# Projections whose fifth product takes half of TensorE's rows, two at a time

### What is the reference?

```python
h = patches @ W_tok + b_tok; h = concat([cls_tok, h])
x = layernorm(h)
q, k, v = x @ W_Q + b_Q, x @ W_K + b_K, x @ W_V + b_V      # 192 -> 12 x 64 each
p = softmax(causal(q @ k.T / 8)); h = h + (p @ v) @ W_O + b_O
x = layernorm(h)
top2 = renormalised two largest of softmax(x @ gate_w + gate_b)
h = h + sum over the two experts of weight * (gelu(x @ w1[e] + b1[e]) @ w2[e] + b2[e])
```

### What was edited?

The fifth product of two outputs (queries and keys of a chunk, or the two halves of the values) is made one behind the other, the first on rows 0 to 63 of the array, the second on rows 64 to 127, each into a bank of its own. For this the low parts of the weights and the high parts of the tokens stand in both halves of the partitions. Queries and keys of a chunk now go to two banks, 0 and 1 or 2 and 3. The bias rows are gone: the biases of queries and keys are added by ScalarE as it takes them out of PSUM, in two instructions per chunk, and the bias of the values goes through the output weights once (`bo_job`) into the output bias. The first loads are cut in two and spread over two queues, with 5 warming products in the place of 11, and pad rows are sent in groups of 2, 3 and 3 with row fetches between them.

```diff
+            def qk_banks(i, c):
+                return (2, 3) if c % 2 and not (i == 1 and c < 3) else (0, 1)
...
-                sp.dma_start(wtok[:, :, :], tok_wt[:, :, :]).then_inc(ld_tokw, 16)
-                load_x(0)
+                sp.dma_start(xin[0][:, 0:KH0, :], xt[0, :, 0:KH0, :]).then_inc(head_x, 16)
+                sp.dma_start(xin[0][:, KH0:KF, :], xt[0, :, KH0:KF, :]).then_inc(x_in[0], 16)
...
+                act.dma_start(wtok[:, 0:KH0, :], tok_wt[:, 0:KH0, :]).then_inc(head_w, 16)
+                act.dma_start(wtok[:, KH0:KF, :], tok_wt[:, KH0:KF, :]).then_inc(ld_tokw, 16)
...
                 next_rows(5)
+                next_rows(6)
                 sp.wait_ge(tables, 2)
-                pad_rows(0, E // 2)
-                next_rows(6)
-                pad_rows(E // 2, E)
-                for t in range(7, NEARLY):
+                pad_rows(0, 2)
+                next_rows(7)
+                pad_rows(2, 5)
+                next_rows(8)
+                pad_rows(5, E)
+                for t in range(9, NEARLY):
                     next_rows(t)
...
-                pool.memset(xparts[D1:P, :, XH1, :], 1.0).then_inc(const_pool, 1)
...
                 def qk_evac(i, c):
                     act.wait_ge(qk_full, i * HC + c + 1)
-                    nc.scalar.copy(qk[:, c, :, :].rearrange("p a t -> p (a t)"), bank[c % 2][:, 0:2 * W2T]).then_inc(qk_out, 1)
+                    for n, b in enumerate(qk_banks(i, c)):
+                        nc.scalar.activation(qk[:, c, n, :], bank[b][:, 0:W2T], ACT.Identity,
+                                             bias=bcol[:, n * HC + c:n * HC + c + 1]).then_inc(qk_out, 1)
...
                     sub_max(t1)
                     if i == 0:
                         dve.wait_ge(ld_bo, 16)
+                        dve.wait_ge(bo_full, 1)
+                        nc.vector.tensor_tensor(bo[:, :], bank[7][0:TT, 0:D], bo[:, :], ALU.add).then_inc(bo_done, 1)
+                        dve.wait_ge(bo_done, 1)
                         residual(0)
...
-                STEPS = ((WHI, XHI, P), (WLO, XHI, P), (WHI, XLO, P), (WHH, XHL, P), (WL1, XH1, D1 + 2))
+                STEPS = ((WHI, XHI), (WLO, XHI), (WHI, XLO), (WHH, XHL))
+                HALVES = (slice(0, D1), slice(D1, P))
                 def qk_proj(i, c):
-                    if c >= 2:
-                        pe.wait_ge(qk_out, i * HC + c - 1)
+                    banks = qk_banks(i, c)
+                    if banks[0] == 2:
+                        if i >= 1:
+                            pe.wait_ge(sub_done, 2 * i)
+                        if c >= 3 and qk_banks(i, c - 2) == banks:
+                            pe.wait_ge(qk_out, 2 * (i * HC + c - 1))
+                    elif c >= 1:
+                        before = c - 1 if qk_banks(i, c - 1) == banks else c - 2
+                        pe.wait_ge(qk_out, 2 * (i * HC + before + 1))
                     elif i >= 1:
-                        pe.wait_ge(v_out, 4 * (i - 1) + c + 1)
-                    b = c % 2
+                        pe.wait_ge(v_out, 4 * (i - 1) + 2)
+                    cols = [slice(n * HD + c * P, n * HD + (c + 1) * P) for n in range(2)]
                     for n in range(2):
-                        cols = slice(n * HD + c * P, n * HD + (c + 1) * P)
-                        for m, (w, x, rows) in enumerate(STEPS):
-                            last = mm(bank[b][:, n * W2T:(n + 1) * W2T], wpq[0:rows, w, cols], xp[0:rows, i, x, :],
-                                      start=(m == 0), stop=(m == len(STEPS) - 1))
+                        for m, (w, x) in enumerate(STEPS):
+                            mm(bank[banks[n]][:, 0:W2T], wpq[:, w, cols[n]], xp[:, i, x, :], start=(m == 0), stop=False)
+                    for n, rows in enumerate(HALVES):
+                        last = mm(bank[banks[n]][:, 0:W2T], wpq[rows, WL1, cols[n]], xp[rows, i, XH1, :], start=False, stop=True)
                     last.then_inc(qk_full, 1)
...
+                def bo_job():
+                    pe.wait_ge(bvrep_done, 1)
+                    pe.wait_ge(ld_wo, 16)
+                    pe.wait_ge(xt_low, NT)
+                    for c in range(HC):
+                        last = mm(bank[7][0:TT, 0:D], zt[0][:, c, :], wo[:, c, :], start=(c == 0), stop=(c == HC - 1))
+                    last.then_inc(bo_full, 1)
...
-                for n in range(11):
+                for n in range(5):
                     mm(bank[3][0:TT, 0:D], zeros[:, 0:TT], zeros[:, :], start=True, stop=True)
...
                     for c in range(2 if i >= 1 else 3, HC):
                         qk_proj(i + 1, c)
+                    if i == 0:
+                        bo_job()
```

More of the change, by code:

```diff
@@ L55, in vit_tower_kernel @@
     acc = out
-    bqkv_split = nc.dram_tensor("bqkv_split", [2, 3 * HD], fp32).ap()
     b1_split = nc.dram_tensor("b1_split", [2, E * F], fp32).ap()
@@ L93, in vit_tower_kernel @@
         res = [resid[0:TT, t * D:(t + 1) * D] for t in range(NT)]
-        BT = NT - 3 * HD // D
-        brow = resid[D1:D1 + 2, BT * D:NT * D]
-        assert 3 * HD == (NT - BT) * D and HD % D == 0
         w1a = w1as[:, 0:EF].rearrange("p (e f) -> p e f", e=E)
@@ L106, in vit_tower_kernel @@
         w1bs = sb("w1bs", [P, 2 * EF])
-        NX = 4
+        NX, KH0 = 4, 2
         XE = KF * W2T
@@ L124, in vit_tower_kernel @@
         at += TT
[L125 to L129, removed]
+        iotai = wb[:, at:at + E].bitcast(i32)
+        at += E
+        idtabi = wb[:, at:at + NT].bitcast(i32)
+        at += NT
         assert at <= 2 * EF
@@ L133, in vit_tower_kernel @@
         w1bh = w1bs[:, :].bitcast(fp32r)[:, EF:2 * EF]
+        bcol = sb("bcol", [P, 3 * HC])
         wo = sb("wo", [P, HC, D])
@@ L166, in vit_tower_kernel @@
             rsa = [sbb(f"rsa{j}", [TT, 1]) for j in range(2)]
-            iotai = sbb("iotai", [P, E], i32)
-            idtabi = sbb("idtabi", [P, NT], i32)
             with nc.sbuf_tensor("qk", [P, HC, 2, W2T], fp32) as qk:
@@ L247, in vit_tower_kernel @@
             ld_wtop, ld_wlow, ld_wo = semb("ld_wtop"), semb("ld_wlow"), semb("ld_wo")
-            ld_bqkv, bhl_done, bhl_w, bhl_in = semb("ld_bqkv"), semb("bhl_done"), semb("bhl_w"), semb("bhl_in")
+            ld_bcol, bvrep_done, bo_full, bo_done = semb("ld_bcol"), semb("bvrep_done"), semb("bo_full"), semb("bo_done")
             ld_b1, b1_ready, b1_w, b1_in = semb("ld_b1"), semb("b1_ready"), semb("b1_w"), semb("b1_in")
@@ L253, in vit_tower_kernel @@
             iotas, pads, pad_w, pad_w2 = semb("iotas"), semb("pads"), semb("pad_w"), semb("pad_w2")
-            whi_done, wlo_done, wbias = semb("whi_done"), semb("wlo_done"), semb("wbias")
-            x_in = [semb(f"x_in{n}") for n in range(NX)]
+            whi_done, wlo_done = semb("whi_done"), semb("wlo_done")
+            head_x, head_w, x_in = semb("head_x"), semb("head_w"), [semb(f"x_in{n}") for n in range(NX)]
             mva_done, rsa_done, mvb_done, rsb_done = semb("mva_done"), semb("rsa_done"), semb("mvb_done"), semb("rsb_done")
@@ L318, in store_h2 @@
                     sp.dma_start(acc[t * TT:t * TT + rows, :], h2[t % 2][0:rows, :]).then_inc(acc_w[t % 2], 16)
-                sp.dma_start(wtok[:, :, :], tok_wt[:, :, :]).then_inc(ld_tokw, 16)
-                load_x(0)
+                sp.dma_start(xin[0][:, 0:KH0, :], xt[0, :, 0:KH0, :]).then_inc(head_x, 16)
+                sp.dma_start(xin[0][:, KH0:KF, :], xt[0, :, KH0:KF, :]).then_inc(x_in[0], 16)
                 sp.dma_start(rowb, row_bias[:, :]).then_inc(ld_rowb, 16)
                 sp.dma_start(ident[:, :], ident_in[:, :]).then_inc(ld_ident, 16)
-                sp.dma_start(braw, b_qkv.rearrange("(p k) -> p k", p=96)).then_inc(ld_bqkv, 16)
                 load_x(1)
+                sp.dma_start(bcol[:, :], b_qkv[:, :]).then_inc(ld_bcol, 16)
                 load_x(2)
@@ L334, in _ @@
                             sp.dma_start(wlow[r * D1:(r + 1) * D1, :], w_qkv[P:D, :]).then_inc(ld_wlow, 16)
-                        sp.wait_ge(bhl_done, 1)
-                        for m in range(2):
-                            sp.dma_start(bqkv_split[m, :].rearrange("(p k) -> p k", p=96), bhl[:, m, :]).then_inc(bhl_w, 16)
                     if n == NX + 1:
-                        sp.wait_ge(bhl_w, 32)
-                        sp.dma_start(brow, bqkv_split[:, :]).then_inc(bhl_in, 16)
                         sp.dma_start(bo[:, :], bo_rows[:, :]).then_inc(ld_bo, 16)
@@ L357, in _ @@
                 sp.wait_ge(h_done, NT)
-                sp.wait_ge(wbias, 3)
                 sp.wait_ge(wlo_done, 12)
@@ L449, in send_rows @@
                             bounds_check=(E + 1) * REGION - 1, oob_is_err=True).then_inc(scat[p], 16)
-                pool.memset(xparts[D1:P, :, XH1, :], 1.0).then_inc(const_pool, 1)
-                pool.wait_ge(const_pool, 1)
-                pool.memset(mhalf[:, :], -0.5).then_inc(const_pool, 1)
+                pool.memset(mhalf[:, :], -0.5).then_inc(const_pool, 2)
```

(80 more changed lines are left out.)

### What did one profiled run look like?

How to read it: one execution, slowest core, us unless ns; L and a number is a source line. 1 busy time by engine, 2 the same in 40 slices (tenths; PEclk the granted TensorE clock), 3 DMA queues, 4 the chain that set the end, 5 groups by cost and what they waited for, 6 DMA issues and landing times.

```text
span 558.9 us, 13176 instructions
## 1 busy us (share of the span) xinstructions
PE 535.2 (96%) x4367; PEld 514.9 (92%) x4368; DVE 373.8 (67%) x1108; ACT 244.7 (44%) x555; POOL 181.6 (32%) x210
## 2 busy tenths in 40 slices
PE   9999999999999999999999999599999999999991
PEld 9989989999999999999999888499999999999991
DVE  3895788678888878778797975365545554555440
ACT  1453355646556554556455563123333333333330
POOL 6332100141414325141423426623333333333332
PEclk9999999999999999999999999989999999999997
DMA  8871047010101011240107412523322222223221
GB/s 325 203 285 68 1 90 150 8 32 12 33 7 34 16 25 34 86 184 8 33 12 254 165 27 52 96 37 49 45 38 47 44 43 42 42 42 43 43 34 16
DMA packets 26510, 39.17 MB, mean 70 GB/s; under 512 B 7740, under 2 KB 23130, under 8 KB 25690
## 3 DMA queue, kind: packets, MB, share of 16 engines
q1 hardware_dynamic: 14206, 25.72, 15.7%
q0 software_dynamic: 11968, 8.09, 10.7%
q10 hardware_dynamic: 288, 4.72, 2.3%
HBM read 27.55 MB, written 10.88 MB: 69 GB/s over the span
## 4 chain that ended last, share of the span: by engine, by line
PE 51%; DMA 19%; DVE 13%; issue 8%; POOL 3%; ACT 2%; SPq 1%; POOLq 1%; DVEq 0%
DMA out<-yout,idx 18%; PE bank L1167 9%; PE bank L1143 7%; PE bank L1261 5%; PE bank L1340 4%; PE bank L1183 4%; PE bank L1246 4%; PE bank L1202 3%; PE bank L1234 3%; DVE rinv L820 2%; POOL queue L446 2%; DVE pr L823 2%; DVE mx L788 1%; ACT pr L570 1%; PE bank L1325 1%
## 5 line engine op out<-in xcount | busy, mean ns | idle before, releaser
L494 POOL DMA_INDIRECT out<-yout,idx x44 | 68.1, 1548 | 128.7 <-issue 86.4
L1340 PE MATMUL bank<-w2s,hidt 128*128 x528 | 94.4, 329 | 1.3 <-ACT hidt L616 0.8
L1340 PEld LDWEIGHTS bank<-w2s,hidt 128*128 128x128 f32 x528 | 88.4, 192 | 2.0 <-issue 1.9
L446 POOL DMA_INDIRECT queue<-xr,sli x44 | 63.2, 1436 | 65.7 <-issue 63.8
L1167 PE MATMUL bank<-xpar,wpq 128*128 128x222 f32 (+1 forms) x660 | 82.9, 279 | 0.4 <-issue 0.2
L1167 PEld LDWEIGHTS bank<-xpar,wpq 128*128 128x128 f32 (+1 forms) x660 | 76.7, 191 | 1.9 <-ACT qk L560 0.5
L987 DVE TENSOR_TENSOR ysum<-bank,b2s 128x192 f32<-128x192 f32 x44 | 15.7, 357 | 82.0 <-PE bank L1340 81.8
L611 ACT ACTIVATE hid<-bank 128x384 f32<-128x384 f32 x88 | 38.4, 488 | 71.2 <-PE bank L1319 71.2
L560 ACT COPY qk<-bank 128x444 f32<-128x444 f32 x66 | 35.0, 530 | 49.3 <-PE bank L1167 49.1
L621 ACT ACTIVATE yout<-ysum,xq 128x192 f32<-128x192 f32 x44 | 20.1, 456 | 76.9 <-DVE ysum L987 76.9
L1261 PE MATMUL bank<-wo,zt 128*111 128x192 f32 x264 | 46.6, 326 | 0.8 <-ACT zt L580 0.8
(11 more groups left out here) (195 smaller groups left out, 1036.1 us busy)
## 6 DMA issues: line engine op xcount, KB each, us to landing
wb<-in_xt SPq DMA_DIRECT2D x11, 666.0 KB, 6.1
xq<-queue SPq DMA_DIRECT2D x44, 97.0 KB, 1.9
w1bs<-in_w SPq DMA_DIRECT2D x2, 1536.0 KB, 14.9
w1as<-in_w SPq DMA_DIRECT2D x1, 3072.0 KB, 10.6
w2s<-in_w ACTq DMA_DIRECT2D x1, 2880.0 KB, 10.5
out<-h SPq DMA_DIRECT2D x21, 83.2 KB
w2s<-in_w ACTq DMA_DIRECT2D x1, 1728.0 KB, 6.4
wb<-in_w_qkv SPq DMA_DIRECT2D x1, 1152.0 KB, 9.9
```

Of the source, the lines that this page charges most:

```text
L446: nc.gpsimd.indirect_dma_start(out=queue[:, :], out_offset=bass.IndirectOffsetOnAxis(sli[p][0:rows, c:c + 1], 0), in_=xr[p][0:rows, j, k, ...
L494: nc.gpsimd.indirect_dma_start(out=acc[:, :], out_offset=bass.IndirectOffsetOnAxis(idx[u][:, :], 0), in_=yout[u][:, :], in_offset=None, bo ...
L1340: last = mm(bank[y_bank(t)][:, 0:D], hidt[:, k, :], w2_f[:, bass.ds(e * (KH * D) + k * D, D)], start=(k == 0), stop=(k == KH - 1))
```

### What were the times without the change?

| what | value |
|---|---|
| median of 3 runs | 560.08 us (559.08 to 563.94) |
| profiled execution, its own time | 560.86 us |
| its span | 558.9 us |
| TensorE matmul (PE), busy | 535.2 us (96%) |
| VectorE (DVE), busy | 373.8 us (67%) |
| ScalarE (ACT), busy | 244.7 us (44%) |
| GpSimd (POOL), busy | 181.6 us (32%) |
| query and key projections, 660 matmuls (L1167) | 82.9 us |
| value projections, 220 matmuls (L1183) | 43.9 us |

### What did the forecast say?

It took TensorE, which never waits through the attention pairs, as the bound. Nine pairs +20 us, first pair +3, start -3, row fetch -4 made +16, giving 576 us, range 564 to 588.

### What happened to the run time?

New time over old: 1.0986, so slower.

The kernel became slower: a median of 616.05 us (613.08 to 619.38) against 560.27 us (559.08 to 563.94), a ratio of 1.0986 with a 95% interval of 1.0949 to 1.1024. The forecast of 576 us had the direction, but 40 of the 56 us are missing in it, and the time lies outside its range. Of all the executions told of here, one of the four of the last experiment (609.15 us) counts as slow; without it that kernel's median is 604.12 us.

A forecast was written before the change was run, and what follows sets the result against it.

The forecast's parts named there:

- pairs of half-row products save time: In the query, key and value products, pairing the fifth products saves about 0.9 us per pair of tiles, 10 over eleven.
- the hole costs its idle time alone: In every pair from the second on, TensorE idles 3 us; less the shorter projections, nine pairs grow by 20 us.
- That chunk 1 has to wait for the subtraction: In pairs from the second on, chunk 1 waits for VectorE to subtract the score maxima: a 3 us hole in TensorE.
- 1.5 to 3 us: Growth of each of nine pairs from the hole, with the shorter projections taken off; 20 us over the nine.
- 0.9 of gain: Saving from shorter projections with paired fifth products, about 0.9 us per pair of tiles.
- the 20 of the sum: Growth of nine attention pairs by the hole, with the shorter projections taken off: +20 us.
- So pairing works, and may hide some 0.8 of every second fifth product: Inferred from score products alternating halves; at 0.12 us per query-key and 0.20 per value product, 10 us over eleven pairs.
- The price of the hole: In pairs from the second on, a 3 us TensorE hole; net of shorter projections, 20 us over nine pairs.
- The first round: In the first pair, 12 folded output bias products stand between its projections and VectorE's normalisation: about 3 us more.
- The start: Ahead of the first pair, the earlier start gives back 2 to 3 us; -3 in the sum.
- The fetch ahead of the pad rows: At the change of stage, rows fetched ahead of pad rows save some 4 of the 5.5 us TensorE waits.
- the 8 of gain: The nine rounds' part of the saving from paired fifth products, forecast as 10 us over eleven pairs.

The follow-up runs named there:

- the last experiment: The change whole, with 20 throwaway products added ahead of chunk 1 in each of the nine later rounds: 605.68 us, ratio 1.0730 to the kernel before.

### Why was the prediction wrong?

The main cause of the measured outcome is that chunk 1 of the next pair's queries and keys was put into banks that still hold scores. TensorE must wait for VectorE's subtraction (nine waits, 21.5 us in all), and behind eight of the nine idle holes it is granted 1.2 GHz instead of 2.4 for 3.4 or 6.8 us. Together these make 36.5 of the 53.3 us lost in the nine later rounds. With chunk 1 back in the banks that hold no scores the kernel took 582.92 us instead of 616.05; with that wait alone put into the kernel before it took 606.06 instead of 560.62. The second cause is the paired products: with both undone the kernel took 561.85 us, which can't be told from before.

In the nine rounds, the profiled executions part the loss of 53.3 us as follows:

| cause | shown by | us |
|---|---|---|
| idle hole | 264.2 us with the hole filled by products, 240.7 without a hole | 23.5 |
| clock behind it | 277.2 us with the change, 264.2 with the hole filled | 13.0 |
| paired products | 240.7 us without a hole, 226.9 with single products too | 13.8 |
| open | 226.9 us, 223.9 before | 3.0 |

The parts depend on the order in which they are taken: with the hole left in place, single fifth products alone gave 9.2 us back in the nine rounds, not 13.8. Two steps of the prediction failed: that pairs of half-row products save time, and that the hole costs its idle time alone.

Point by point:

- **That chunk 1 has to wait for the subtraction: right.** The forecast read it from the place of the chunk in TensorE's order (215.67 us before) and the end of the subtraction (218.72). The hole was said to be 3 us less what VectorE comes earlier; it measured 2.4 us a round on the average (21.5 / 9) as a wait, and 23.5 us over nine rounds when filled and then removed. The forecast's "1.5 to 3 us" a pair leaves at its upper end nothing off for the projections; a hole of 3.05 less 0.9 of gain is 2.15 us, 19 over nine pairs, near the 20 of the sum.
- **"So pairing works, and may hide some 0.8 of every second fifth product": the step that failed in sign.** The two products of a pair do run together (0.37 us for both). But the score products, from which it was inferred, stay on half the rows for 24 in succession, while a chunk changes from all rows to halves and back for two. Around each pair no weights are loaded ahead over the border, which fits an array that empties there. A chunk of 222 columns took 1.36 us instead of 1.13, a loss of 0.23 us, where about 0.10 us of gain had been counted (0.8 of 0.12). Over the nine rounds it was 13.8 us lost in the place of some 8 won (10 over eleven pairs): 22 us of the error.
- **The price of the hole: a term left out.** The sum took the idle time alone. The work behind eight of the nine holes ran at half clock: the 12 output products took 3.61 us instead of 2.11 in the round shown. Filling the hole with products that are thrown away gave 13.0 us back in the nine rounds, though chunk 1 still waited for the subtraction.
- **The first round: 3 us forecast, 7.0 measured.** The folded bias products do hold VectorE up, as was said (it waits 7.7 us for them). But with single fifth products and at full clock throughout the round still took 28.35 us, 5.0 more than before: two of its chunks waited 0.9 and 0.7 us for their one pair of banks to be emptied, a third waited 1.3 for the subtraction, and the folded products took 2.0 us of TensorE. The other 2.0 us came with the pairs and with 6.8 us at half clock; these two were not separated.
- **The start: 3 us of gain forecast, none measured.** The second scores start at 66.3 us, 66.1 before. The first transposes started 0.95 us earlier (12.29 us, 13.24 before), and the dearer chunks in the first stage used that up (1.35 us up to the next work, 1.19 before, six times, and the embedding behind each 2.04 us, 1.95 before).
- **The fetch ahead of the pad rows: 4 us forecast, about right.** TensorE's wait for rows there fell from 5.5 to 0.9 us, and the stretch behind the last scores from 245.6 to 240.1. With the wait went the stretch at half clock behind it.

In sum: +20 +3 -3 -4 = +16 was forecast; +53.3 +7.0 +0.2 -5.5 was measured, the 55.1 us between the spans. Of the difference in the nine rounds (33 us) the sign of the pairs is 22 and the clock 13; the hole was some 4.5 us smaller than forecast (23.5 us; the 20 of the sum with the 8 of gain added back are 28), and 3 stay open.

That a hole costs clock could have been read from the trace of the kernel before. Behind its one long wait, 5.5 us for rows, the window (us, busy times of PE, PEld, DVE, ACT and POOL, granted clock, DMA share, GB/s) shows TensorE at 0.51 of full clock:

```profile
361.30:368.00 6.70, 5.91 (x18) 5.47 (x19) 2.94 (x18) 0.87 (x2) 1.57 (x2) 0.51 0.39 72
```

### What carries over to other kernels?

On an engine that never waits, a buffer borrowed from a neighbour is priced by asking who empties it last and when; on TensorE the clock behind the hole comes on top, here more than half as much again as the hole (13.0 and 23.5 us), and filler work in the hole buys the clock back but not the time. Products on halves of the rows were quick where many follow one another (24 score products in 1.48 us); one pair between full-row products cost 0.23 us more than it saved at 222 columns. Several pairs in a row, which might share the cost of the two borders, were not tried. To size such a pair, compare the start of the work behind it with that of the work ahead, not the group's busy time, which fell (36.3 to 25.9 us) while the kernel became slower.

### What did the runs show of the hardware that was not expected?

- Holes of 1.60 to 3.20 us between stretches of dense products were followed by a stretch at 1.2 GHz in eight of nine rounds; the hole of 1.14 us was not. Length alone does not decide: with single fifth products a hole of 3.24 us was not followed by one, while holes of 2.01 and 2.86 us were. In the round shown the fall came after products had run at full clock again for 1 us (the hole ends at 252.5 us, the fall comes at 253.5); in the nine rounds it came between 0.3 us before the end of the hole and 1.5 us behind it. The stretches lasted 3.4 or 6.8 us. The page "TensorE: Matmul & The Clock Gate" of the Trainium skill, section HAM oscillation, tells of a kernel whose clock falls when waits stand between groups of products; the trace agrees in kind, and the filled hole (clock 1.00 where it was 0.50) shows that the idleness is the cause here.
- A change between products on all 128 rows and on 64 rows costs time both ways: the pair's loads start 0.11 us after the last full load has ended, where loads otherwise overlap, and the next chunk's first load 0.30 us behind the pair's. With 66 rows, as before, the product runs with the others at 0.11 us each.
